# Order of GpSimd and ScalarE work in an attention stage: scatters, a Wo load and Wq splits change places

**Profile.** How to read it: one execution, slowest core, us unless ns; L and a number is a source line. 1 busy time by engine, 2 the same in 40 slices (tenths; PEclk the granted TensorE clock), 3 DMA queues, 4 the chain that set the end, 5 groups by cost and what they waited for, 6 DMA issues and landing times. The chain is left out here.

```text
span 1972.7 us, 27604 instructions
## 1 busy us (share of the span) xinstructions
PE 1773.3 (90%) x8625; PEld 1466.3 (74%) x8625; DVE 1310.9 (66%) x3348; ACT 679.9 (34%) x1192; POOL 682.0 (35%) x553
## 2 busy tenths in 40 slices
PE   7889999999999999999998999722999969999997
PEld 5667778877878877878876777622899858888885
DVE  5556657587677587678577576532788846666667
ACT  3334332233332232332233322201555544333331
POOL 2222211034114025115015131034777734444543
PEclk9989999999999999999998999955999989999998
DMA  5348785455565445456445465113999861222222
GB/s 190 134 148 296 287 342 175 160 205 200 182 218 198 166 158 198 178 213 205 153 160 188 181 222 182 44 55 121 302 320 319 271 231 48 91 85 81 68 63 91
DMA packets 137908, 351.71 MB, mean 178 GB/s; under 512 B 26438, under 2 KB 37574, under 8 KB 126280
## 3 DMA queue, kind: packets, MB, share of 16 engines
q1 hardware_dynamic: 99688, 305.40, 44.2%
q10 hardware_dynamic: 17632, 33.04, 4.7%
q0 software_dynamic: 20480, 11.94, 2.1%
HBM read 254.51 MB, written 150.99 MB: 206 GB/s over the span
## 5 line engine op out<-in xcount | busy, mean ns | idle before, releaser
L733 DVE SCALAR_TENSOR_TENSOR a_sq<-a_q_exp,a_sq 128x512 f32<-128x512 f32 x128 | 101.6, 794 | 195.6 <-ACT a_sq L568 195.6
L66 PE MATMUL a_q_ps<-a_wq,a_xq 128*128 128x512 f32 x512 | 204.0, 398 | 19.3 <-POOL a_wq L423 9.8
L66 PE MATMUL a_out_ps<-a_mo,a_st 128*128 128x512 f32 x512 | 212.8, 416 | 7.2 <-DVE a_st L758 7.2
L67 PE MATMUL a_out_ps<-a_mo,a_st 128*128 128x512 f32 x512 | 207.3, 405 | 0.0
L68 PE MATMUL a_out_ps<-a_mo,a_st 128*128 128x512 f32 x512 | 207.2, 405 | 0.0
L67 PE MATMUL a_q_ps<-a_wq,a_xq 128*128 128x512 f32 x512 | 202.8, 396 | 0.0
L68 PE MATMUL a_q_ps<-a_wq,a_xq 128*128 128x512 f32 x512 | 202.4, 395 | 0.0
L430 POOL TENSOR_TENSOR a_wo<-a_raw,a_wo 128x512 fp32r<-128x512 f32 x64 | 82.8, 1294 | 326.1 <-ACT a_wo L548 326.0
L1597 POOL DMA_INDIRECT s_got<-expert_rows,s_slot x128 | 148.2, 1158 | 114.1 <-DVE s_slot L1765 59.4
L566 ACT ACTIVATE a_q_exp<-a_q_ps 128x512 f32<-128x512 f32 x128 | 76.5, 598 | 294.5 <-PE a_q_ps L68 294.5
L445 POOL DMA_INDIRECT slot_rows<-a_x_norm,a_slot_of x112 | 117.1, 1045 | 141.7 <-DVE a_xt_norm L942 110.8
(11 more groups left out here) (248 smaller groups left out, 4638.6 us busy)
## 6 DMA issues: line engine op xcount, KB each, us to landing
a_wq<-wq_split SPq DMA_DIRECT2D x56, 1024.0 KB, 5.1
kv_wo_split<-a_mo SPq DMA_DIRECT2D x16, 1536.0 KB, 6.4
a_mo<-kv_wo_split SPq DMA_DIRECT2D x16, 1536.0 KB, 8.0
x_turned_split<-a_xt SPq DMA_DIRECT2D x32, 512.0 KB, 2.9
a_xq<-x_turned_split SPq DMA_DIRECT2D x32, 512.0 KB, 5.2
slot_rows<-a_x_res SPq DMA_DIRECT2D x8, 2048.0 KB, 14.6
e_x_in<-slot_rows SPq DMA_DIRECT2D x32, 512.0 KB, 5.6
e_up<-in_up SPq DMA_DIRECT2D x32, 512.0 KB, 5.6
```

The source lines that it names most:

```text
L66: pe.matmul(out, lhs[0], rhs[0], start=first, stop=False, skip_group_check=True)
L67: pe.matmul(out, lhs[0], rhs[1], start=False, stop=False, skip_group_check=True)
L733: dve.scalar_tensor_tensor(out=sq[:, s % 2, :], in0=q_exp[:, :], scalar=1.0, in1=sq[:, s % 2, :], op0=ALU.min, op1=ALU.add).then_inc(d_sq, 1)
```

**Starting point.**

| what | value |
|---|---|
| median of 3 runs | 1970.99 us (1969.49 to 1973.97) |
| profiled execution, its own time and its span | 1974.54 us, span 1972.7 us |
| TensorE busy, matmuls | 1773.3 us, 90% of the span |
| VectorE busy | 1310.9 us, 66% |
| ScalarE busy | 679.9 us, 34% |
| GpSimd busy | 682.0 us, 35% |
| mean granted TensorE clock | 0.946 of full speed |
| GpSimd Wo split, 128x512 | 64 times, mean 1294 ns |
| GpSimd scatter issue, from x_norm | 112 times, mean 1045 ns |

**Task.**

```python
# x: (4, 1024, 512) float32
q = hidden @ Wq.T + bq; k = hidden @ Wk.T + bk; v = hidden @ Wv.T + bv   # hidden = layernorm(x)
sq, sk = elu_plus_one(q), elu_plus_one(k)          # 16 query heads, 4 key heads, D = 128
kv = einsum('bhsd,bhse->bhde', sk, v)
attn = einsum('bhsd,bhde->bhse', sq, kv) / (einsum('bhsd,bhd->bhs', sq, sk.sum(axis=2)) + 1e-6)
x = x + layernorm(attn @ Wo.T)
# then, per token of layernorm(x): the 4 best of 32 experts are chosen; its row goes to at most
# 256 places per expert; relu(x @ up)**2 @ down for each, weighted and summed
x = x + layernorm(routed + shared)
```

**Patch.** Three lists are reordered; no operation is added or taken away. GpSimd's 16 scatters of a chunk, four in each of steps (0, 1), (0, 2), (0, 3), (1, 0), become 4, 5, 4 and 3 in steps (0, 1), (0, 2), (0, 3), (1, 1). In the first three groups GpSimd splits the Wq blocks of a step before the step's last Wo block. In steps with t = 1, ScalarE copies matrix block 1 before it issues the next Wo load, which waits until GpSimd has split the block that the buffer held.

```diff
-SCATTERS = {(0, 1): (0, 4), (0, 2): (4, 8), (0, 3): (8, 12), (1, 0): (12, 16)}
+SCATTERS = {(0, 1): (0, 4), (0, 2): (4, 9), (0, 3): (9, 13), (1, 1): (13, 16)}
@@ gpsimd, slot(c, g, t)
-                if t >= 1 and makes(n):
-                    wo_low(made(n) * HPG + t + 2)
                 if n < G - 1 and t >= 1:
                     for i in ([KC * (n + 1) + t - 1] if t < 3 else [KC * (n + 1) + 2, KC * (n + 1) + 3]):
                         wq_low(i)
+                if t >= 1 and makes(n):
+                    wo_low(made(n) * HPG + t + 2)
@@ scalar, slot(c, g, t)
+                if t == 1 and makes(n):
+                    state_high(n, 1, ka_ps)
                 if makes(n):
                     load_wo(made(n) * HPG + t + 3)
                 if t == 1 and makes(n):
-                    state_high(n, 1, ka_ps)
                     wo_high(made(n) * HPG + 3)
```

**Outcome.** Change in run time: -1.2%.

The changed kernel takes 1946.36 us (median of 4 runs, 1944.61 to 1948.99) against 1970.24 us for the kernel before in the same comparison: ratio 0.9879, 95% interval 0.9857 to 0.9902, so 24 us or 1.2% faster. A ratio is estimated from all runs of its comparison and need not equal the quotient of the two medians. Its profiled execution took 1945.06 us, with a span of 1943.2 us.

The account below looks back on a forecast made before the run. TensorE was taken to bound the attention stage, waiting on PSUM evictions and operand splits from other engines. From 1971 us, 20 (stalls behind scatters) and 12 (Wq splits) were subtracted, giving 1939 us, range 1928 to 1956.

Parts of the forecast that it names:

- The Wq term: Query groups 1 to 3: Wq splits put before the Wo split start earlier, removing most of 9.8 us waits; 12 us gained.
- some of the slow matmuls: Matmuls behind TensorE's 9.8 us of waits for Wq low halves; counted partly within the 12 us estimate.
- the other stalls: Step (1, 0) of chunks 2, 4, 6: TensorE waits behind four scatters, about 4.9 + 2.9 = 7.8 us each, three cost 23.
- The scatter term: Chunks 2, 4, 6: with no scatters in (1, 0), TensorE's waits for matrix blocks shrink; 20 us counted of 23.
- The change removes it twice over: Step (1, 0), chunks 2, 4, 6: no scatters there, and ScalarE's block copy no longer queues behind its Wo load; 20 us.
- the fifth scatter in (0, 2) mostly fills idle time: GpSimd in step (0, 2): the scatter added there mostly uses idle time; no size given.
- The rival way: Scatters in (1, 1) and later Wo splits put 5 us stalls into six or more steps; about 1980 us, slower 0.03.

**Why the prediction held in direction and range, and which terms were wrong.**

The prediction was 1939 us, 1928 to 1956, faster with 0.92. Measured were 1946.36 us: inside the range, 7 us above the likeliest time. The forecast gain was 32 us, 20 from the stalls behind the scatters and 12 from the Wq splits; the measured one is 24 us, and both terms were off, one each way. The step lengths put 15.8 us on the Wq splits (3.8 more than forecast) and 17.6 us on the scatters (2.4 less), and 7.0 us of loss that the forecast did not hold; that the total stayed near is in part luck. Steps are named (chunk, group, tile).

- **Main cause of the gain.** GpSimd works through its list in order, and two things TensorE waits for stood behind work that was not urgent. The Wq splits stood behind a Wo split that waits for the end of ScalarE's step: putting them first on GpSimd, with nothing else changed, took the kernel from 1974.79 to 1952.24 us (ratio 0.9897, 0.9879 to 0.9915), and three steps of 12.2 to 13.1 us became 7.3 us each. The Wo split stood behind four scatters in step (1, 0) of the even chunks: moving the scatters, alone, took it to 1966.45 us (ratio 0.9959, 0.9943 to 0.9975), the net of 17.1 us gained in three steps of the even chunks and 8.3 us lost in two steps of the odd ones.
- **The Wq term, 12 us, was too small.** The term of the sum that was mis-sized is this one: only "some of the slow matmuls" were counted behind 9.8 us of waits. The three steps shortened by 15.8 us: 1.6 us for each us of wait. The prediction had the same factor in hand for the other stalls (7.8 us of cost for 4.91 us of idle time) and did not use it here. That TensorE's half clock is part of a stall's price shows in matmuls of 0.63 us after the wait where others take 0.39 us; the granted clock over step (4, 1, 1) of the kernel before was 0.82, and 1.00 in the changed one. The two levels are 1.2 and 2.4 GHz. The Trainium skill, "TensorE: Matmul & The Clock Gate", Part 1, says that the clock is held at half rate after idleness; by that rule a removed wait gives back more than its own length, and the three steps agree, with 15.8 us for 9.8 us of waits. Not every wait has this price: in step (3, 1, 1) of the changed kernel TensorE waited 2.78 us, its granted clock stayed at 1.00, and the step lengthened by 3.0 us; in (5, 1, 1) it waited 2.23 us, the clock was 0.87, and the step lengthened by 4.0 us.
- **The scatter term, 20 us, held in the even chunks but not net.** Three stalls at 7.8 us each were named, 20 us counted. The steps in the even chunks shortened by 6.3, 7.7 and 3.6 us, 17.6 in sum. In chunk 6, where no key tiles are left and TensorE has less other work in the step, VectorE's normalisation falls under GpSimd's residual additions and the next Wo split, and TensorE still waits 3.81 us for a matrix block; it had waited 5.67 and 1.92 us in that step before.
- **"The change removes it twice over" was wrong.** It held ScalarE's reordering to be a second remedy for the same stall. Alone it shortened the three steps by 1.6, 2.9 and 2.2 us (ratio 0.9956, 0.9933 to 0.9979), because TensorE's next product needs the Wo split itself and not only the copy; and with it undone and the other two edits kept the kernel was no slower (1945.17 us, ratio 0.9867, interval 0.9850 to 0.9883, beside 0.9879 for all three edits; 0.7 us in the sum of the three steps). So what it saves is a part of what moving the scatters saves, and not a sum with it.
- **What was not foreseen: 7.0 us lost in the odd chunks.** The additions that the removed scatters had held back were not looked at in the prediction. In steps (3, 1, 1) and (5, 1, 1) the second pair of residual additions now runs at the start of the step, on top of VectorE's normalisation: a 128x4 operation took 1.15 us in place of 0.17 and a 128x512 one 1.71 in place of 0.69, and TensorE waited 2.23 to 2.78 us for the result. With that pair alone moved later, both steps fell from 12.34 and 13.34 to 10.44 and 10.45 us, 4.8 of the 7.0 us, and the kernel to 1940.10 us (ratio 0.9834, 0.9816 to 0.9853, against 0.9879, 0.9857 to 0.9902, for the whole change). With the old scatters back in the odd chunks they fell to 9.31 us, and the kernel to 1939.44 us (ratio 0.9827, 0.9806 to 0.9849); that this is the time forecast for the whole change is a coincidence. The step of the prediction by which "the fifth scatter in (0, 2) mostly fills idle time" failed in the odd chunks: by the timelines that scatter puts the first pair of additions 1.27 us later against VectorE's work, which fits the other 2.2 us, though no run moved it alone. The Trainium skill, "SBUF — State Buffer", section "Who interferes with whom", says that GpSimd shares a port pair with VectorE, that an operation of VectorE with two SBUF inputs contends with a GpSimd instruction that reads SBUF, and that the one that does not get the pair fully blocks. By that rule the 128x512 multiplication, whose two inputs lie in SBUF, waits for the addition, and the trace agrees: it ended 0.54 us behind it. The 128x4 operation has one input and was held too, until 0.03 us behind its addition.
- **The rival way, about 1980 us, did not come about.** It had the three scatters in (1, 1) and the later Wo splits stall TensorE. No stall of 5 us appeared: the longest wait for a matrix block fell from 5.7 to 4.2 us. In the changed kernel the scatters of (1, 1) in chunk 5 start at 895.57 us, 8 us behind the wait that ended at 887.33; and with these scatters in place the wait fell to 0.87 us when only the additions moved.
- **What stays open.** The step lengths give 28.6 us between two profiled executions, the medians 24 us. The choice of the profiled executions accounts for a gap of that size: that of the kernel before took 1974.54 us, 4.3 above its median, that of the changed one 1945.06 us, 1.3 below. Steps outside the table differ by up to 2.1 us in either direction between profiles, and their share in the medians was not separated.

**What to carry to other kernels.**

On an engine that keeps its order, put what the bottleneck waits for ahead of what only has to be done some time, and look which of the two resources the bottleneck needs before crediting a second fix: an early copy is worth only what is left once the other operand is there, here 1.6 to 2.9 us of a stall of some 7. Work that is moved away also releases what stood behind it: list what will start earlier, and check it against VectorE's operations with GpSimd's beside them. Price a TensorE wait with the slow matmuls that may follow it: here 1.6 times its length in three steps, but only 1.1 times in a step where the clock stayed up.

**What the runs showed of the hardware that was not expected.**

A tiny VectorE operation can be the victim: 128x4 elements took 1.15 us beside a GpSimd 128x512 addition and 0.17 us without. In these rows the loss follows how long the GpSimd instruction still has to run and not the size of VectorE's own: the 128x4 operation lost 0.98 us with 1.12 us of the addition left, the 128x512 multiplication 1.02 us with 1.17 us left. Scatter issues beside the same multiplication did not slow it (0.69 us). In chunk 6 of the changed kernel the same happened to the 128x128 products, 1.36 and 1.33 us in place of 0.28, beside the end of the residual additions and a Wo split:

```profile
1032.11 1.36 DVE L744 SCALAR_TENSOR_TENSOR a_q_exp<-a_sq,a_ksum 128x128 f32<-128x128 f32 x1
...
1033.40 1.33 DVE L744 SCALAR_TENSOR_TENSOR a_q_exp<-a_sq,a_ksum 128x128 f32<-128x128 f32 x1
...
1034.66 0.28 DVE L744 SCALAR_TENSOR_TENSOR a_q_exp<-a_sq,a_ksum 128x128 f32<-128x128 f32 x1
```

TensorE's clock also fell with no listed wait. In step (6, 3, 0) of the changed kernel the slow matmuls begin behind the router's narrow products of 32 columns; the step took 12.01 us at a granted clock of 0.86, and 10.46 us at 1.00 in the kernel before. Timeline of TensorE there, kernel after (the first row holds the last 13 of 32 narrow products):

```profile
1088.24 1.93 PE L1132 MATMUL a_kb_ps<-a_gate,a_xt_norm 128*128 128x32 f32 x13
1089.98 0.77 PE L66 MATMUL a_out_ps<-a_mo,a_st 128*128 128x512 f32 x1
```

In the profiles of the six other kernels the step took 11.99 to 12.03 us. Each kernel has one profile, so whether the fast one is chance or belongs to the kernel before is not shown; 1.5 us of the difference to it come from this step alone.
